# A shorter first block of a sort, and the second joining, a projection, a feed-forward and the relation products as one interleaved stage

### What is the reference?

```python
edge_index = stack([src, dst])
h = relu(layernorm(x));  x = x + L0(h, edge_index, edge_attr_18, ...)     # attention over edges, sums by src
# L1: attention over edges, sums by dst, then
#   out = segment_sum(attn * v[src], dst).reshape(n, 256) @ Wo + bo
#   x = x + alpha * out
#   xn = layernorm(x) * ln2_g + ln2_b
#   x = x + beta * (gelu(xn @ W1 + b1) @ W2 + b2)                           # W1 256x1024, W2 1024x256
# L2: all_h = einsum('ni,rio->nro', relu(layernorm(x)), weight)             # 8 relations, 256x256 each
#   agg = segment_sum(all_h[src, rel], dst), then a batch norm
# L3: attention over edges with W 256x256, sums by dst, plus bias
```

### Which lines change?

The first block of the sort issues one load for the five last columns of each edge vector instead of five, and it no longer clears and loads the node features or loads the layer 0 weights; GpSimd clears them in the second block and SyncE loads them at the end of that block's loads. From the joining of layer 1 to the relation products there is one phase, `join_and_forward`, in place of seven. It loads all weights, the kept x and the kept h beside the splitting of the ends, and then runs steps of five blocks in a fixed interleaved order: `sums` (the ends of a group), `join`, `out` (output projection), `forward` (feed-forward) and `tables` (relation products). The gain and offset of the layer norm, alpha and beta are folded into weights and biases. The product of a row of ones that added the second bias is gone, and the relation products are stored in pieces of 512 columns.

```diff
-        PARTS = RCOL + 2
+        PARTS = 3
...
-                    rest = dram[MAIN * P:MAIN * P + RCOL * P].rearrange("(g p o) -> g p o", p=P, o=1)
-                    for g in range(RCOL):
-                        sp.dma_start(tile[:, MAIN + g:MAIN + g + 1], rest[g]).then_inc(loaded[k], 16)
+                    with nc.allow_non_contiguous_dma(reason="the last columns hold neighbouring edges in neighbouring partitions"):
+                        sp.dma_start(tile[:, MAIN:MAIN + RCOL], dram[MAIN * P:MAIN * P + RCOL * P].rearrange("(g p) -> p g", p=P)
+                                     ).then_inc(loaded[k], 16)
                     sp.dma_start(tile[0:RLAST, MAIN + RCOL:MAIN + RCOL + 1],
                                  dram[E - RLAST:E].rearrange("(p o) -> p o", o=1)).then_inc(loaded[k], 16)
-                full = (NB - 1) * BN
-                sp.wait_ge(x_cleared, 2)
-                sp.dma_start(x[0:BN, 0:NB - 1, :], A["x"][0:full].rearrange("(b p) w -> p b w", p=BN)).then_inc(x_in, 16)
-                sp.dma_start(x[0:LAST, NB - 1, :], A["x"][full:N]).then_inc(x_in, 16)
                 sp.wait_ge(filled, len(loads) + 1)
                 for c in range(2):
-                    sp.dma_start(duo_w[c * FA:c * FA + FA, c * H:c * H + H], A["L1_gnn_We"]).then_inc(weights_in, 16)
-                sp.dma_start(qkv_w[:], A["L0_gnn_Wqkv"].rearrange("(k p) n -> p k n", p=P)).then_inc(weights_in, 16)
-                sp.dma_start(qkv_b[:], A["L0_gnn_bqkv"].rearrange("(o n) -> o n", o=1).to_broadcast([P, QW + KV])).then_inc(weights_in, 16)
+                    sp.dma_start(duo_w[c * FA:c * FA + FA, c * H:c * H + H], A["L1_gnn_We"]).then_inc(duo_in, 16)
 
             @block.vector
             def _(dve):
-                dve.memset(x[96:P], 0.0).then_inc(x_cleared, 1)
-                dve.wait_ge(x_cleared, 1)
-                dve.memset(x[:, NB - 1, :], 0.0).then_inc(x_cleared, 1)
...
+            @block.gpsimd
+            def _(pool):
+                pool.memset(x[96:P], 0.0).then_inc(x_cleared, 1)
+                pool.wait_ge(x_cleared, 1)
+                pool.memset(x[:, NB - 1, :], 0.0).then_inc(x_cleared, 1)
...
+                full = (NB - 1) * BN
+                sp.wait_ge(x_cleared, 2)
+                sp.dma_start(x[0:BN, 0:NB - 1, :], A["x"][0:full].rearrange("(b p) w -> p b w", p=BN)).then_inc(x_in, 16)
+                sp.dma_start(x[0:LAST, NB - 1, :], A["x"][full:N]).then_inc(x_in, 16)
+                sp.dma_start(qkv_w[:], A["L0_gnn_Wqkv"].rearrange("(k p) n -> p k n", p=P)).then_inc(weights_in, 16)
+                sp.dma_start(qkv_b[:], A["L0_gnn_bqkv"].rearrange("(o n) -> o n", o=1).to_broadcast([P, QW + KV])).then_inc(weights_in, 16)
...
-                pe.wait_ge(weights_in, 64)
+                pe.wait_ge(duo_in, 32)
...
-                dve.wait_ge(weights_in, 64)
+                dve.wait_ge(weights_in, 32)
...
+def stages_of_forward():
+
+
+    yield from (("sums", 0), ("join", 0), ("sums", 1), ("out", 0), ("join", 1), ("sums", 2), ("forward", 0), ("out", 1), ("join", 2),
+                ("sums", 3), ("tables", 0), ("join", 3), ("forward", 1), ("out", 2), ("sums", 4), ("tables", 1), ("join", 4),
+                ("forward", 2), ("out", 3), ("tables", 2), ("forward", 3), ("out", 4), ("tables", 3), ("forward", 4), ("tables", 4))
+
+
+def join_and_forward(nc, C, L, label, home, x, rel, x_kept, h_kept, out_w, out_b, alpha_dram, ln, w1, b1, w2, b2, beta_dram, rel_w):
+
...
+        class Weights(Alone):
+
+
+            @staticmethod
+            def sync(sp):
+                with nc.allow_non_contiguous_dma(reason="vectors with an element per row of the weights"):
+                    for tile, v in ((gain, ln[0]), (offset, ln[1])):
+                        sp.dma_start(tile[:], v.rearrange("(k p) -> p k", p=P)).then_inc(vectors_in, 16)
+                    sp.dma_start(bias1[:], b1.rearrange("(f p) -> p f", p=P)).then_inc(vectors_in, 16)
+                for tile, v in ((alpha, alpha_dram), (beta, beta_dram)):
+                    sp.dma_start(tile[:], v.rearrange("(o n) -> o n", o=1).to_broadcast([P, 1])).then_inc(vectors_in, 16)
+                for tile, v in ((bias_o, out_b), (bias2, b2)):
+                    sp.dma_start(tile[:], v.rearrange("(o n) -> o n", o=1).to_broadcast([P, DIM])).then_inc(vectors_in, 16)
+                for tile, w in ((weight1, w1), (weight_o, out_w), (weight2, w2)):
+                    sp.dma_start(tile[:], w.rearrange("(k p) n -> p k n", p=P)).then_inc(weights_in, 16)
+                load_h(sp, 0)
+                load_h(sp, 1)
+                sp.dma_start(x[:], x_kept).then_inc(x_in, 16)
+                for r in range(R):
+                    sp.dma_start(weight_r[:, :, r * DIM:r * DIM + DIM], rel_w[r].rearrange("(k p) n -> p k n", p=P)).then_inc(relations_in, 16)
+
...
+            @block.tensor
+            def _(pe):
+                count = {"turn": 0, "out": 0, "forward": 0, "tables": 0}
+
+                def turn(rows):
+                    t = count["turn"]
+                    if t >= 2:
+                        pe.wait_ge(turned_copied, t - 1)
+                    for k in range(2):
+                        last = pe.transpose(ps[:, TURNED + t % 2, P * k:P * k + P], rows[:, P * k:P * k + P], C.ident[:])
+                    last.then_inc(turned, 1)
+                    count["turn"] += 1
+                    return t
+
+                def banks_free():
+                    pe.wait_ge(y_ready, count["out"])
+                    pe.wait_ge(x_ready, count["forward"])
+                    pe.wait_ge(staged, CHUNKS * count["tables"])
+
+                def turn_out(b):
+                    pe.wait_ge(joined_rows, 3 * (b // GROUP) + 3)
+                    return turn(home[:, b, :])
+
+                def multiply_out(b, t):
+                    pe.wait_ge(turned_copied, t + 1)
+                    if b % GROUP >= 2:
+                        pe.wait_ge(y_ready, b - 1)
+                    for k in range(2):
+                        last = pe.matmul(ps[:, RESULT[b % 2], 0:DIM], turned_t[:, t % 3, k, :], weight_o[:, k, :], start=(k == 0), stop=(k == 1))
+                    last.then_inc(out_done, 1)
+                    count["out"] += 1
+
+                def turn_forward(b):
+                    pe.wait_ge(yn_ready, b + 1)
+                    return turn(yn[:, b % 3, :])
+
+                def hide(b, t):
+                    pe.wait_ge(turned_copied, t + 1)
+                    for f in range(FB):
+                        if f % FH == 0 and b % GROUP:
+                            pe.wait_ge(hidden_ready, FB * (b - 1) + f + FH)
+                        for k in range(2):
+                            last = pe.matmul(ps[:, HIDDEN + f // FH, P * (f % FH):P * (f % FH) + P], weight1[:, k, f * P:f * P + P],
+                                             turned_t[:, t % 3, k, :], start=(k == 0), stop=(k == 1))
+                        if f % FH == FH - 1:
+                            last.then_inc(hidden_mult, 1)
+
+                def second(b):
+                    pe.wait_ge(x_ready, b)
+                    for f in range(FB):
+                        if f % FH == 0:
+                            pe.wait_ge(hidden_ready, FB * b + f + FH)
+                        last = pe.matmul(ps[:, RESULT[b % 2], 0:DIM], hidden[:, b % 2, f, :], weight2[:, f, :], start=(f == 0), stop=(f == FB - 1))
+                    last.then_inc(forward_done, 1)
+                    count["forward"] += 1
+
+                def turn_tables(b):
+                    pe.wait_ge(h2_ready, b + 1)
+                    return turn(h2[:, b % 3, :])
+
+                def chunks(b, t):
+                    pe.wait_ge(turned_copied, t + 1)
+                    for c in range(CHUNKS):
+                        if count["tables"]:
+                            pe.wait_ge(staged, CHUNKS * (b - 1) + c + 1)
+                        for k in range(2):
+                            last = pe.matmul(ps[:, CHUNK_BANK[c], :], turned_t[:, t % 3, k, :], weight_r[:, k, CHUNK * c:CHUNK * c + CHUNK],
+                                             start=(k == 0), stop=(k == 1))
+                        last.then_inc(chunk_done, 1)
+                    count["tables"] += 1
+
+                for stage_name, g in stages_of_forward():
+                    first, last_block = GROUP * g, GROUP * g + GROUP - 1
+                    if stage_name == "sums":
+                        for b in members(g):
+                            sum_block(pe, C, L, S, b)
+                    elif stage_name == "out":
+                        if g == 0:
+                            pe.wait_ge(vectors_in, 112)
+                            pe.wait_ge(weights_in, 48)
+                            for f in range(FB):
+                                for k in range(2):
+                                    last = pe.matmul(ps[:, RESULT[0], f:f + 1], weight1[:, k, f * P:f * P + P], offset[:, k:k + 1],
```

(190 more changed lines are left out.)

475 lines of the change are left out of this document (105 added, 370 removed).

### What did one profiled run look like?

How to read it: one execution, slowest core, us unless ns; L and a number is a source line. 1 busy time by engine, 2 the same in 40 slices (tenths; PEclk the granted TensorE clock), 3 DMA queues, 4 the chain that set the end, 5 groups by cost and what they waited for, 6 DMA issues and landing times. The chain is left out here.

```text
span 10330.6 us, 145500 instructions
## 1 busy us (share of the span) xinstructions
PE 6681.7 (65%) x33974; PEld 4945.5 (48%) x33975; DVE 5164.1 (50%) x14789; ACT 3777.5 (37%) x11211; POOL 5105.3 (49%) x5137
## 2 busy tenths in 40 slices
PE   7555555555546777777688888857844444566665
PEld 7444444444434555555456656536433333344444
DVE  6555554444434555556577777751122223344446
ACT  3222222222214554555266666612200000566663
POOL 0555555555544444444156666500166664565663
PEclk9666666666668888889899999969866667777677
DMA  7211101111114333334255555510333333333332
GB/s 216 81 13 13 13 13 20 25 24 24 25 21 103 101 100 101 101 101 106 77 152 160 159 156 156 139 39 8 127 89 88 91 88 72 85 88 87 88 88 52
DMA packets 1014939, 849.97 MB, mean 82 GB/s; under 512 B 752318, under 2 KB 841965, under 8 KB 1011003
## 3 DMA queue, kind: packets, MB, share of 16 engines
q0 software_dynamic: 258592, 652.19, 23.2%
q1 hardware_dynamic: 710037, 147.81, 7.4%
q10 hardware_dynamic: 45780, 44.08, 1.3%
HBM read 723.02 MB, written 120.67 MB: 82 GB/s over the span
## 5 line engine op out<-in xcount | busy, mean ns | idle before, releaser
L1128 POOL DMA_INDIRECT edges_kv<-kv,edges_rec x1712 | 1847.4, 1079 | 1502.8 <-issue 722.7
L1238 PE MATMUL banks<-edges_kv,edges_hot 128*128 128x288 f32 (+2 forms) x5136 | 1732.6, 493 | 799.2 <-DVE edges_kv L1512 687.8
L1238 PEld LDWEIGHTS banks<-edges_kv,edges_hot 128*128 128x128 f32 x5136 | 1167.8, 238 | 1189.5 <-issue 321.2
L1669 POOL DMA_INDIRECT edges_rows<-rel,edges_rec x856 | 818.1, 956 | 1180.8 <-DMA edges_rec<-by_dst_records 910.4
L551 POOL DMA_INDIRECT by_src_records<-sort_by_src_rec,sort_pos_i x808 | 780.9, 966 | 829.1 <-issue 497.2
L681 PE MATMUL banks<-sort_table,sort_hot_hi_t 128*128 128x128 f32 x3232 | 879.7, 417 | 383.2 <-DVE sort_junk L622 335.0
L551 POOL DMA_INDIRECT by_dst_records<-sort_by_dst_rec,sort_pos_i x808 | 780.7, 966 | 659.6 <-ACT sort_by_dst_rec L594 319.2
L1128 POOL DMA_INDIRECT edges_kv<-feat,edges_rec x856 | 822.9, 961 | 548.5 <-issue 307.1
L1685 PE MATMUL banks<-edges_rows,edges_hot 128*128 128x256 f32 x1712 | 606.1, 517 | 703.6 <-DVE agg L1717 275.4
L622 DVE SCALAR_TENSOR_TENSOR sort_junk<-banks,sort_hot_lo 128x128 bf16<-128x128 f32 x1616 | 408.8, 287 | 1294.3 <-remote 1164.4
L681 PEld LDWEIGHTS banks<-sort_table,sort_hot_hi_t 128*128 128x128 f32 x3232 | 698.1, 297 | 450.5 <-DVE sort_junk L622 389.4
(11 more groups left out here) (446 smaller groups left out, 13560.8 us busy)
## 6 DMA issues: line engine op xcount, KB each, us to landing
edges_kv<-kv,edges_rec POOLq DMA_INDIRECT x1712
sort_feat<-in_edge_attr_dram SPq DMA_DIRECT2D x100, 256.0 KB, 3.6
rel<-tables_stage SPq DMA_DIRECT2D x25, 1008.0 KB
by_dst_records<-by_dst_blank ACTq DMA_DIRECT2D x1, 17120.0 KB, 54.2
edges_rec<-by_dst_records SPq DMA_DIRECT2D x107, 160.0 KB
edges_rows<-rel,edges_rec POOLq DMA_INDIRECT x856
edges_kv<-feat,edges_rec POOLq DMA_INDIRECT x856
by_src_records<-sort_by_src_rec,sort_pos_i POOLq DMA_INDIRECT x808
```

The source lines that it names most:

```text
L1128: pool.indirect_dma_start(kv[:, r, c, 0:koff + DIM], None, tab, bass.IndirectOffsetOnAxis(ap=reci[:, r, c, idx:idx + 1], axis=0)).then_inc ...
L1238: last = pe.matmul(ps[:, 6 + m % 2, 0:OW], hot[:, b % 2, c, :], kv[:, b % BUFS, c, koff:koff + OW], start=(c % 2 == 0), stop=(kind != 1 an ...
L1669: pool.indirect_dma_start(rows[:, b, c, :], None, tab, bass.IndirectOffsetOnAxis(ap=reci[:, b, c, idx:idx + 1], axis=0)).then_inc(gathered ...
```

### How fast was the old version?

| what | value |
|---|---|
| time, median of 3 runs | 10335.26 us |
| profiled execution: its own time, its span | 10332.28 us, 10330.6 us |
| TensorE (PE) busy, of the span | 6681.7 us, 65% |
| VectorE (DVE) busy | 5164.1 us, 50% |
| GpSimd (POOL) busy | 5105.3 us, 49% |
| ScalarE (ACT) busy | 3777.5 us, 37% |
| mean granted TensorE clock | 0.778 |

### Did it help?

New time over old: 0.9822, so faster.

The kernel takes 10142.12 us after the change (median of 9 runs, 10112.46 to 10203.77), against 10330.27 us before (10 runs, 10313.8 to 10363.23). The ratio is 0.9822 with a 95% interval of 0.9801 to 0.9844: faster by about 188 us, or 1.8%. The profiled execution took 10122.82 us, its span is 10121.1 us.

What follows compares the result with a forecast made beforehand. TensorE's work plus gaps between phases were taken to bound the 685 us stretch; 473 us of work and 45 us of gaps make about 520. Gains of 165 and 18 us, together 183, give 10,152 us, range 10,105 to 10,195.

Steps and rivals of the forecast that it cites:

- the largest term of the gain: From summing the ends to the last relation product: 685 us becomes about 520, a gain near 165 us.
- TensorE's work at full clock: Same stretch: sums and other products 64 us, output projection 32, feed-forward 190, relation products 177, transposes 10; about 473 us.
- New gaps: Same stretch: first joining, last norm before the last tables, and about twenty step borders leave 45 us open.
- The forecast's own bounds: From 6730 us, where the ends are summed, to about 7415 us, where the last relation product is evicted; some 685 us.
- The step borders: At each of twenty borders between steps, about 1.5 us open, partly table loads of ScalarE; part of the 45 us.
- The stores: Stores in pieces were unlikely to bound: they carry the same bytes at the same 150 GB/s.
- The first block: First block of the sort: SyncE issues 14 of some 34 loads, gaining 18 us; the loads themselves then limit.
- The way to the slower side: Stops keep TensorE at half clock: 473 us become about 945, kernel about 10,610 us; slower by over 0.3% given 0.02.

### Why was the prediction right?

It forecast 183 us of gain (10,152 us, range 10,105 to 10,195); 188 us came (10,142 us). The mechanism was right, and the largest term of the gain was 13 us too small.

**The main cause.** From the second joining to the relation products the time was TensorE's work plus the time it stood still between seven separate phases. As one stage with five groups interleaved, this stretch takes 528.3 us in place of 705.9, which is 177.6 us less, against 188 us for the whole kernel: 129.8 us less standing still (59.9 in place of 189.7) and 47.8 us less busy time. With the sort put back as it was, the stretch still took 528.4 us and the kernel was 171 us faster than the kernel before beside it.

**What in the stage does it.** More than half is the interleaved order: with the same instructions and the same early loads, but each group's steps one right after the other, the stretch took 621.3 us, 93.0 us more. Of these, 67.4 us are waits and 25.6 us busy time at a lower clock. Loads beside the splitting of the ends are worth 18.3 us: started only after the first join, they made it 546.6 us. The other 84.6 us, which even the group-by-group order saves against the kernel before, are 62.3 us less standing still, after the waits that this order opens, and 22.3 us less busy time, 17.4 of it the product that added the second bias. How the 62.3 us split between barriers, second and third loads of weights, and norms over all 25 blocks at once was not tried apart.

**TensorE's work at full clock, put at 473 us.** The size was right: 465.8 us busy from the first sum to the last relation product. Part of that is luck. The sum leaves out work: the feed-forward keeps 50 of its 52 instructions per block, not 48, and the transposes that were dropped take 9.0 us; a new product of the norm's offset takes 3.6 us. And it adds up the busy times of groups, which overlap: all groups of TensorE in the whole stretch add up to 489.4 us, while the engine is busy 468.4 us. The two errors go against each other. The step from half to full clock came as forecast: the output projection and its transposes went from 64.2 to 36.5 us (forecast: about 32). The Trainium skill, "TensorE: Matmul & The Clock Gate", Part 1, says that the clock is halved after idle time and comes back under sustained work; the traces agree: granted 0.50, the lower of its two levels, while the separate projection ran after a wait for its loads, 0.98 in the mean from the first sum to the last product of the interleaved stage, and 0.88 over the stretch when the group-by-group order opened five waits of 8.4 to 11.9 us between its steps, where TensorE was busy 25.6 us longer with the same instructions.

**New gaps, put at 45 us.** From the first sum to the last relation product TensorE stood still for 26.7 us. The forecast's own bounds reach 9 us before the first sum and 5 us past the last product; within these it stood still for 40.8 us, and 685 us became 506.6, not 520. So the gain of that term was 178 us, not 165: of the 13 us, 7 are the work, 4 the gaps, and 2 were rounding. The step borders cost no more than the 1.5 us each that were allowed: the largest sums over all borders are 4.8, 4.1 and 3.8 us. ScalarE's table loads in the stretch went from 3 to 14 (1283 ns each, 18 us in all); no wait of TensorE for ScalarE was longer than 3.0 us, but how much of the 18 us lies open was not taken apart.

**The stores, said not to bound.** They did not: the stores of the relation products now go in 100 pieces of 252 KB, and of ScalarE's copies into the pieces, which have to wait until a piece is stored, none is listed as waiting for a store; their 96 waits, 104.9 us in all, are for TensorE.

**The first block, put at 18 us.** At the first scatter this was too much: it started 11.5 us earlier, and 12.6 and 14.7 us earlier in two kernels with the changed sort than in the one with the sort put back. At the first gather of layer 0 it cannot be told from what came: 16.0 us, and 11.1 and 20.5 us between those kernels. That the block would end when SyncE has fewer loads to issue was right, and it ended 26.6 us earlier. The number of loads is only part of it, though: the 16 fewer loads of edge vectors shorten SyncE's issuing by 8.5 us (21.8 to 13.3), while one of the moved loads alone, the 101 KB of the last node features right behind 3024 KB of the others, had held SyncE for 12.75 us. The step that was mis-sized is what follows: only the loads themselves were thought to take some back, but the second block, now begun earlier, took 15.7 us longer for the same 2022 TensorE instructions. Some 7 us of it is the node features' load, which the change put at that block's end, on top of the last stores: with that load moved behind the first scatter, the scatter started 7.1 us earlier still. The other part is at the block's front, where it now runs beside the fill of the record table: 83 instructions in the first 26.6 us in place of 171, some 8.5 us, or 80 in place of 126, some 4.4 us, by the kernels run beside the one with the sort put back; ScalarE's first issue of a store took 8.63 us in place of 0.34. That the fill is the cause was not tried. The two errors, 13 us too little in the stage and some 2 to 6.5 us too much in the sort, partly cancel.

**The way to the slower side** was that the alternating steps leave TensorE so many stops that it stays at half clock. It did not happen (0.98), but it was the right thing to fear: the same work in the group-by-group order, with waits of up to 11.9 us between the steps, ran at 0.88. (The time given for that case, 10,610 us, should by its own terms be some 10,620.)

**What the whole time cannot tell.** The profiled executions differ by 209.5 us, the medians by 188. The 209.5 us are 177.6 in the stage, 16.0 in the sort, and 16.2 in the edges of layers 0 and 1 and the first joining, whose code is the same and which took between 3519.5 and 3610.4 us in the six profiled executions.

### What carries over to other kernels?

Where stages follow each other over the same blocks and the busiest engine idles at each border, cut the blocks into groups and put another group's work into each chain that leaves the engine; here the order alone gave 93 us of 178, of which 26 were the higher clock. Estimate such a stage as the bounding engine's work at full clock, read from its rows (count every group, and take the busy time of the engine over a window where groups overlap), plus what must still lie open at the start and the end; the borders between steps, some twenty here, cost 26.7 us together with all other waits inside the stage. A load or a block that is moved earlier meets what runs there: look for large fills and stores beside its new place before booking the whole gain.

### What was not expected of the hardware?

A small VectorE copy took as long as the GpSimd memset beside it. GpSimd's group of instructions at the start of the second block, after:

```profile
L375 POOL MEMSET x<- 32x6400 f32 x1 | 5.4, 5427 | 10.0 <-POOLq L271 10.0
```

VectorE's copy of 25x428 elements beside it takes 5.62 us in place of 0.37: it begins together with the 5.43 us memset that the change moved to GpSimd, and ends 0.2 us after it. All four kernels with that memset on GpSimd show 5.62 us; with the sort put back, where VectorE does the memset itself, the copy takes 0.37 us again. There it also starts later, when less of the fill of the record table is left to write, so the memset alone was not isolated. The Trainium skill, "GPSIMD Engine Reference", Specifications, says that GpSimd's SBUF interfaces are shared with VectorE, with contention for VectorE instructions in a two-port mode or with two SBUF inputs; this trace fits that if the copy, which has one input, ran in such a mode, which the rows do not show. In the stage, VectorE's step of 128x5 elements after the first norm (933 ns in the mean, 171 ns after the second) may be a case of the same, but was not tried apart.

An issue of a DMA can hold its engine: one issue of a 128 KB store lasted 8.63 us on ScalarE, and no activation ran meanwhile, so TensorE waited 6.4 us for a copy. It was issued while the 10272 KB of the fill were under way through the same queue. SyncE shows the like: its issue of 101 KB of node features, right behind 3024 KB, lasted 12.75 us before and 7.23 us after. What holds the issue was not isolated.
